# First feed-forward unit prepared inside the attention's last batch, halves of a batch in turned order

## Chip, core and metric

The kernel runs on one core of a Trainium2 chip, as one launch. The metric is device time in microseconds, the median over several runs. The engines are TensorE (PE, with its weight loads PEld), VectorE (DVE), ScalarE (ACT), GpSimd (POOL) and SyncE (SP, which here issues nearly all transfers).

## What is computed

One transformer block with adaptive layer norm on 8 batches of 1024 tokens of width 256, in fp32. From a conditioning vector come six modulations per batch (shift, scale and gate for each half of the block). Cut to what matters:

```
h = layernorm(x) * (1 + ca) + sa
x = x + ga * attention(h)          # 64-token windows every 128 tokens; token 0 attends to the whole batch
h = layernorm(x) * (1 + cb) + sb
x = x + gb * ffn(h)                # up to 1024 with sign(w1)*mean|w1|, GELU, down to 256 with sign(w2)*mean|w2|
```

Token 0 of each batch has a global attention of its own. Its eight rows (one per batch) are finished together, after the last batch.

## The kernel before

**Two blocks.** `phase_a` is the attention, `phase_b` the feed-forward. Each is one block of the program with a queue of instructions per engine, written out by hand as `iteration(b, par)`. An engine works through its own queue strictly in the order written, and semaphores tie the queues together. The second block starts on every engine only when all engines have come to the end of the first.

**Attention.** It runs over 8 batches, with one iteration more (b = 8) for what is left of batch 7. In each iteration an engine mixes the current batch b, the rest of batch b-1 and the start of batch b+1. The scores go in four steps m = 0 to 3: `scores` (PE), `shift_scores` (DVE: row maximum, subtract), `exponentials` (ACT), `invert_sums` (DVE: row sums, reciprocal), `turn_probs` (PE transposes), `copy_turned` (ACT) and `mix` (PE). `take_context` (DVE) scales with the inverse sums, `window_out` (PE) projects, `gate_out` (DVE) and `add_out` (POOL) add the result to x, and SP stores it (`store_win` for the tokens in windows, `store_rest` for the others) in the DRAM tensor `x1_between`.

**The bank ring.** Most PE results of the attention go through two PSUM banks that are used in turn, in an order fixed by `RING`. A use waits until the use two places earlier has been taken out. In the last batch the extra use `A2` follows, for the mean of |w2|.

**Work of the last batch (b = 7).** The last iterations also prepare the feed-forward weights: `mean_w1` and `magnitudes_w2` on DVE, the signs on ACT, `mean_w2` on PE (into ring use `A2`, taken by DVE in `take_mean_w2`). The global tokens are finished there too: `global_totals` and `global_values` on PE in iteration 7, `take_global_values`, `global_out` and `finish_tokens` in iteration 8. Afterwards SP stores the eight token rows over row 0 of each batch in `x1_between`.

**Hand-over.** When the token rows have landed, SP loads the first two feed-forward units of 512 tokens (batch 0, both halves) into `x_pair`. DVE takes statistics and normalises the first one (`first_unit_statistics`, `normalise_first_unit`), with the inverse root on POOL between the two. Then the first block ends.

**Feed-forward.** 16 units of 512 tokens. For one unit: statistics and normalisation (DVE, POOL), `turn_x` (PE transposes), `modulate` (ACT: the rounded part `h_hi` and the full value `h_new`), `low_h` (POOL: `h_lo`, the remainder), `up` (PE, 8 groups of 4 matmuls), GELU (ACT), `low_activation` (DVE), `down` (PE), `scale_result` (DVE), `add_result` (POOL), store (SP). A unit's preparation runs one unit ahead. That of unit 0 has nothing before it: its transposes, modulation and split stand at the start of the second block, in front of the first `up`.

The order of DVE in iteration 7 matters for the change. It was:

```
shift_scores(b, 1); take_context(b - 1, 1 - par, 1); take_turn(b, par)
mean_w1(); invert_sums(b, 1); gate_out(b - 1, 1 - par, 0)
shift_scores(b, 2); take_mix(b); spread_sums(); magnitudes_w2(); invert_sums(b, 2)
shift_scores(b, 3); take_context(b, par, 0); take_flip(b); modulate_mix(); invert_sums(b, 3)
gate_out(b - 1, 1 - par, 1)
```

Of the kernel before, what the change touches and what calls it, by code (L numbers as in the profile page):

```python
# [5 lines left out]
ALU = mybir.AluOpType  # L6
# [33 lines left out]
RING_LAG = {"V0": 0, "V1": 0, "I0": 0, "F": 0, "I1": -1, "W0": -1, "W1": -1}  # L40
RING_BEFORE = 22
# [26 lines left out]
def ring_uses(it):  # L68

    if it < 0:  # L70
        return list(RING_FIRST)
    uses = [n for n in RING if 0 <= it + RING_LAG.get(n, 1) < NB]
    return uses + ["A2"] if it == NB - 1 else uses


def ring_use(name, b):


    it = b if name == "A2" else b - RING_LAG.get(name, 1)
# [8 lines left out]
def adaln_block(nc, x, wq, bq, wk, bk, wv, bv, wo, bo, w1, w1t, b1, w2t, b2, ct, wmod, wkt, ident_in, hmask_in, out):  # L88
# [3 lines left out]
    with ExitStack() as ctx:  # L92
# [11 lines left out]
        h_full = sb("h_full", [P, EC, L])  # L104
        first = FirstUnit(sb, sem)
# [7 lines left out]
        phase_a(nc, psum, ident, modt, neg_half, x_pair, h_full, first, ffn, x1_stored, x_in_loaded,  # L113
                x, wq, bq, wk, bk, wv, bv, wo, bo, w1, w1t, b1, w2t, b2, ct, wmod, wkt, ident_in, hmask_in, gates, x1)
        phase_b(nc, psum, ident, modt, neg_half, x_pair, h_full, first, ffn, x1_stored, x_in_loaded, gates, x1, out)
# [12 lines left out]
class FirstUnit:  # L128


    def __init__(self, sb, sem):
# [9 lines left out]
        self.xn_ready = sem("f_xn_ready")  # L141

# [6 lines left out]
def phase_a(nc, psum, ident, modt, neg_half, x_pair, h_full, first, ffn, x1_stored, x_in_loaded,  # L149
            x, wq, bq, wk, bk, wv, bv, wo, bo, w1, w1t, b1, w2t, b2, ct, wmod, wkt, ident_in, hmask_in, gates, x1):  # L150
    with ExitStack() as ctx:
# [30 lines left out]
        x_n = sb("x_n", [P, 2, 8, E])  # L182
# [5 lines left out]
        h_hi = sb("h_hi", [P, EC, HALF], F32R)  # L188
        h_lo = sb("h_lo", [P, EC, HALF], F32R)
# [57 lines left out]
        x_n_first = h_full[:, 0, :].rearrange("p (t e) -> p t e", e=E)  # L247
# [102 lines left out]
        def _(sp):  # L350
# [38 lines left out]

            load_x_ln(0, 0)  # L390
# [19 lines left out]
            def iteration(b, par):  # L410
# [5 lines left out]
                if known_from(b, 1) and known_below(b, NB):  # L416
# [13 lines left out]
            sp.wait_ge(g_taken, G_OUT)  # L430
            sp.dma_start(x1[:, 0, :], g_x_again[:]).then_inc(g_stored, 16)
            sp.wait_ge(g_stored, 16)
            sp.wait_ge(x1_stored, 16 * X1_STORES)
            for half in range(2):
                sp.wait_ge(xn_ready[half], NB)
            for v in range(2):
                sp.dma_start(x_pair[:, TT * v:TT * (v + 1), :], ffn_units(x1)[v]).then_inc(x_in_loaded[v], 16)

        @block.tensor
        def _(pe):  # L440
# [259 lines left out]

            def iteration(b, par):
# [1124 lines left out]
```

## Time and profile before

| what | value |
|---|---|
| median of 3 runs | 618.43 us (617.16 to 618.53) |
| profiled execution, its own time | 622.26 us |
| its span, first to last instruction | 620.4 us |
| mean granted TensorE clock over the span | 0.961 of full |
| busy share: PE / PEld / DVE / ACT / POOL | 89 / 76 / 71 / 60 / 47 % |
| last attention matmul ends, first `up` matmul starts | 333.4 us, 355.4 us |

Busy shares are averages over two very different stages: the attention up to about 337 us and the feed-forward from about 350 us. A change to the seam between the two is read at the seam.

### The profile page before, as it was taken

The page shows a single profiled execution, that of the slowest core. Times are in us where ns is not written, and L with a number is a line of the kernel's source. Part 1 is how long each engine was busy: PE and PEld are TensorE (multiplying, and loading weights), DVE is VectorE, ACT ScalarE, POOL GpSimd, SP SyncE. Part 2 cuts the span into 40 slices and gives each one's busy share as a digit, 9 for nine tenths or more (in the row PEclk, how much of TensorE's full clock was granted, in tenths as well). Part 3 has the DMA queues.
Part 4 walks back from the last instruction along what each step waited for, and adds up shares of the span by engine and source line. Part 5 has one row for each costly group of instructions (what it writes and reads, how often), then busy time and mean ns, then how long its engine had stood idle before and what let it go on. Part 6 is the DMA issues. An engine that isn't in the chain of part 4 may idle for free. (4 is left out here: it accounts for less than half of the span.)

```text
span 620.4 us, 14471 instructions
## 1 busy us (share of the span) xinstructions
PE 550.0 (89%) x5168; PEld 468.9 (76%) x5168; DVE 440.4 (71%) x1057; ACT 372.4 (60%) x588; POOL 293.8 (47%) x269
## 2 busy tenths in 40 slices
PE   2596999997999999999884279999999999999997
PEld 2475787875778787878762158999999999999997
DVE  2729796867578686856952378888888888888863
ACT  2325795764758586765720285777776677766650
POOL 0500535363244536352441345666666666666642
PEclk9977999998999999999987599999999999999999
DMA  9702041433406159231321211222222222222111
GB/s 220 183 2 79 3 134 48 119 97 93 123 1 166 48 142 285 64 83 52 95 51 53 85 43 42 78 78 76 76 76 76 76 76 76 76 76 76 35 35 68
DMA packets 52201, 52.22 MB, mean 84 GB/s; under 512 B 3608, under 2 KB 51376, under 8 KB 52152
## 3 DMA queue, kind: packets, MB, share of 16 engines
q1 hardware_dynamic: 49800, 50.06, 28.0%
q10 hardware_dynamic: 2352, 1.47, 1.1%
q8 instruction: 35, 0.57, 0.4%
q14 instruction: 14, 0.11, 0.1%
HBM read 34.72 MB, written 16.79 MB: 83 GB/s over the span
## 5 line engine op out<-in xcount | busy, mean ns | idle before, releaser
L1607 PE MATMUL bank<-signs,act_hi 128*128 128x256 f32 x512 | 124.0, 281 | 0.5 <-DVE act_lo L1705 0.4
L1607 PE MATMUL bank<-signs,act_lo 128*128 128x256 f32 x512 | 123.9, 281 | 0.0
L1648 ACT ACTIVATE bank<-bank,ffn_small 128x512 f32<-128x512 f32 x128 | 95.1, 754 | 38.8 <-PE bank L1595 38.8
L1595 PE MATMUL bank<-f_h_hi,signs 128*128 128x512 f32 x256 | 104.9, 410 | 6.0 <-POOL f_h_lo L1748 3.5
L1705 DVE TENSOR_TENSOR act_lo<-bank,act_hi 128x512 fp32r<-128x512 f32 x128 | 86.8, 690 | 30.2 <-ACT bank L1648 28.0
L1595 PE MATMUL bank<-f_h_lo,signs 128*128 128x512 f32 x256 | 101.9, 398 | 0.0
L1607 PEld LDWEIGHTS bank<-signs,act_hi 128*128 128x128 f32 x512 | 96.5, 188 | 3.9 <-DVE act_lo L1705 1.2
L1607 PEld LDWEIGHTS bank<-signs,act_lo 128*128 128x128 f32 x512 | 96.5, 188 | 2.5
L1000 DVE TENSOR_REDUCE row_sum<-prob 128x16 f32<-128x1024 f32 x32 | 39.0, 1219 | 46.3 <-ACT prob L862 46.3
L1646 ACT ACTIVATE act_hi<-bank,ffn_small 128x512 fp32r<-128x512 f32 x64 | 50.2, 784 | 34.1 <-PE bank L1595 34.1
L879 ACT COPY prob_t<-bank 128x512 f32<-128x512 f32 x64 | 34.6, 590 | 57.9 <-PE bank L520 57.8
L1771 POOL TENSOR_TENSOR y<-y,y_tmp 128x256 f32<-128x256 f32 x64 | 47.4, 741 | 33.8 <-DVE y_tmp L1714 33.8
L1703 DVE CAST act_hi<-bank 128x512 fp32r<-128x512 f32 x64 | 43.7, 683 | 24.7 <-ACT bank L1648 24.7
L1595 PEld LDWEIGHTS bank<-f_h_hi,signs 128*128 128x128 f32 x256 | 48.8, 191 | 15.4 <-issue 5.7
L1377 POOL TENSOR_TENSOR rstd<-var_eps,neg_half 128x4 f32<-128x4 f32 x16 | 16.5, 1034 | 82.1 <-DVE var_eps L1027 82.1
L1595 PEld LDWEIGHTS bank<-f_h_lo,signs 128*128 128x128 f32 x256 | 48.9, 191 | 8.3
L1395 POOL TENSOR_TENSOR h_lo<-h_full,h_hi 128x512 fp32r<-128x512 f32 x16 | 20.7, 1298 | 67.0 <-ACT h_full L812 66.6
L1764 POOL TENSOR_TENSOR y<-x_pair,out_bias 128x1024 f32<-128x1024 f32 x16 | 38.4, 2402 | 25.8 <-DMA out<-y 25.7
L1748 POOL TENSOR_TENSOR f_h_lo<-f_h_new,f_h_hi 128x512 fp32r<-128x512 f32 x32 | 41.3, 1292 | 9.6 <-ACT f_h_hi L1635 9.5
L1634 ACT ACTIVATE f_h_new<-bank,f_mod_now 128x512 f32<-128x512 f32 x32 | 24.9, 777 | 32.0 <-PE bank L1582 32.0
L991 DVE TENSOR_TENSOR prob<-bank,row_max 128x512 f32<-128x512 f32 x64 | 41.2, 685 | 2.7
L520 PE MATMUL bank<-ident,prob 128*128 128x128 f32 x256 | 36.2, 287 | 4.4 <-issue 4.4
(175 smaller groups left out, 1216.6 us busy)
## 6 DMA issues: line engine op xcount, KB each, us to landing
x_pair<-x_between SPq DMA_DIRECT2D x16, 512.0 KB, 3.9
out<-y SPq DMA_DIRECT2D x15, 512.0 KB, 2.9
x_pair<-in_x SPq DMA_DIRECT2D x24, 256.0 KB, 4.0
x_win<-in_x SPq DMA_DIRECT2D x16, 256.0 KB, 4.1
x_between<-x_win SPq DMA_DIRECT2D x16, 256.0 KB
x_rest<-in_x SPq DMA_DIRECT2D x8, 256.0 KB
x_between<-x_rest SPq DMA_DIRECT2D x8, 256.0 KB
f_gate_now<-gates_between SPq DMA_DIRECT2D x16, 128.0 KB, 3.7
```

What stands on the lines that cost most here:

```text
L520: done = nc.tensor.transpose(turned[j2][:, p * P:(p + 1) * P], prob[:, m % 2, at:at + P], ident[:])
L991: done = nc.vector.tensor_tensor(prob[:, m % 2, j2 * 512:(j2 + 1) * 512].rearrange("q (s k) -> q s k", k=WIN), rows[j2], row_max[:, j2, :] ...
L1000: nc.vector.reduce_sum(row_sum[:, c, m % 2, :], prob[:, m % 2, :].rearrange("q (s k) -> q s k", k=WIN), AX).then_inc(dve_step, 1)
L1595: done = nc.tensor.matmul(hidden[f % 4][:], w1_sign[:, e, f * P:(f + 1) * P], h[:, par, e, :], start=e == 0 and h is h_hi, stop=e == EC - ...
L1607: done = nc.tensor.matmul(result[t % 2][:, 0:E], a[:, par, f, t * P:(t + 1) * P], w2_sign[:, f, :], start=f == 0 and a is act_hi, stop=f = ...
L1646: nc.scalar.activation(act_hi[:, par, f, :], bank, ACT.Gelu, scale=alpha1[:, f:f + 1], bias=bias1[:, f:f + 1])
L1648: nc.scalar.activation(bank, bank, ACT.Gelu, scale=alpha1[:, f:f + 1], bias=bias1[:, f:f + 1]).then_inc(gelu_done, 1)
L1703: nc.vector.tensor_copy(act_hi[:, par, f, :], bank).then_inc(f_step, 1)
L1705: nc.vector.tensor_tensor(act_lo[:, par, f, :], bank, act_hi[:, par, f, :].bitcast(F32), ALU.subtract).then_inc(act_lo_ready, 1)
L1748: nc.gpsimd.tensor_tensor(h_lo[:, par, c, :], h_new[:, c, :], h_hi[:, par, c, :].bitcast(F32), ALU.subtract).then_inc(f_h_lo_ready, 1)
L1764: nc.gpsimd.tensor_tensor(y[:, par, :, :], x_in[:, par, :, :], out_bias[:].unsqueeze(1).broadcast_to([P, TT, E]), ALU.add).then_inc(y_star ...
L1771: nc.gpsimd.tensor_tensor(y[:, par, t, :], y[:, par, t, :], y_tmp[:, t % 2, :], ALU.add).then_inc(y_ready, 1)
```

## The change

The feed-forward takes the two halves of a batch in turned order: `unit_at(v, par)` makes unit 0 the second half of batch 0, which holds no token 0, and unit 1 the first half. Thus the first unit's rows are complete in DRAM long before the attention ends. They are now loaded by SP in iteration 7, behind that batch's own loads. DVE takes the statistics in iteration 7 before `mean_w1`, and normalises after `magnitudes_w2`; POOL forms the inverse root between the two. PE transposes at the end of iteration 7 into two new ring uses `T0` and `T1`, ACT modulates there and POOL splits. `h_hi` and `h_lo` of the attention are reused for it and now live outside both blocks. Also: `take_mean_w2` moves from iteration 8 to the end of iteration 7, `take_global_values` to the front of iteration 8, and `global_out` in front of the last `mix`. SP now stores the token rows, waits for them and loads the second unit before the last `store_win`. The second block starts with `up` of unit 0.

```diff
+RING_LAST = ["A2", "T0", "T1"]
...
+def unit_at(v, par):
+    return v + 1 - 2 * par
...
 # SP
+            def load_unit(v):
+                for half in range(2):
+                    sp.wait_ge(xn_ready[half], NB)
+                sp.dma_start(x_pair[:, TT * v:TT * (v + 1), :], ffn_units(x1)[unit_at(v, v)]).then_inc(x_in_loaded[v], 16)
...
                     load_rows(b, par)
                     load_gate(b, par)
+                if isinstance(b, int) and b == NB - 1:
+                    load_unit(0)
...
+                if isinstance(b, int) and b == NB:
+                    sp.wait_ge(g_taken, G_OUT)
+                    sp.dma_start(x1[:, 0, :], g_x_again[:]).then_inc(g_stored, 16)
+                    sp.wait_ge(g_stored, 16)
+                    load_unit(1)
                 if known_from(b, 1):
                     store_win(b - 1, 1 - par)
             batches(sp, iteration)
-            sp.wait_ge(g_taken, G_OUT)
-            sp.dma_start(x1[:, 0, :], g_x_again[:]).then_inc(g_stored, 16)
-            sp.wait_ge(g_stored, 16)
-            sp.wait_ge(x1_stored, 16 * X1_STORES)
-            for half in range(2):
-                sp.wait_ge(xn_ready[half], NB)
-            for v in range(2):
-                sp.dma_start(x_pair[:, TT * v:TT * (v + 1), :], ffn_units(x1)[v]).then_inc(x_in_loaded[v], 16)
...
 # PE
+            def turn_first_unit(c):
+                bank = ring_bank(f"T{c}", NB - 1)
+                pe.wait_ge(first.xn_ready, 1)
+                for t in range(TT):
+                    done = nc.tensor.transpose(bank[:, t * P:(t + 1) * P], ffn_rows.x_n[:, t, c * P:(c + 1) * P], ident[:])
+                done.then_inc(stage_full, 1)
...
                 if prev:
                     turn_inverse(b - 1, 1)
-                    mix(b - 1, 3, 1 - par)
                 if isinstance(b, int) and b == NB:
                     global_out()
+                if prev:
+                    mix(b - 1, 3, 1 - par)
...
                 if last:
                     global_values()
+                    turn_first_unit(0)
+                    turn_first_unit(1)
...
 # ACT
+            def modulate_first_unit(c):
+                bank, free = filled(f"T{c}", NB - 1)
+                shift, scale = modt[:, SB, c, 0:1], modt[:, CB, c, 0:1]
+                nc.scalar.activation(h_hi[:, c, :], bank[:], ACT.Identity, scale=scale,
+                                     bias=shift).then_inc(first.h_hi_ready, 1)
+                nc.scalar.activation(ffn_rows.h_new[:, c, :], bank[:], ACT.Identity, scale=scale, bias=shift).then_inc(free, 1)
...
                 if nxt:
                     take_queries(b + 1, 1)
+                if last:
+                    modulate_first_unit(0)
+                    modulate_first_unit(1)
...
 # DVE
+                if isinstance(b, int) and b == NB:
+                    take_global_values()
                 if prev:
                     take_context(b - 1, 1 - par, 1)
                 if cur:
                     take_turn(b, par)
                 if isinstance(b, int) and b == NB:
-                    take_mean_w2()
-                    take_global_values()
+                    finish_tokens()
                     gate_out(b - 1, 1 - par, 0)
-                    finish_tokens()
                 if after:
                     statistics(b + 2, 0)
                 if last:
+                    first_unit_statistics()
                     mean_w1()
...
                     spread_sums()
                     magnitudes_w2()
+                    normalise_first_unit()
...
                     gate_out(b - 1, 1 - par, 1)
+                if last:
+                    take_mean_w2()
...
             batches(dve, iteration)
-            first_unit_statistics()
-            normalise_first_unit()
...
 # POOL
+                if last:
+                    power_first_unit()
                 if cur:
                     spread_inverse(b, 0)
...
                     add_out(b - 1, 1 - par, 1)
+                if last:
+                    low_first_unit(0)
+                    low_first_unit(1)
...
 # feed-forward: preparation of unit 0 taken out
-            turn_x(0, 0)
-            turn_x(0, 1)
...
-            modulate(0, 0, 0)
-            modulate(0, 0, 1)
...
-            pick_modulation(0, 0, 0)
...
-            low_h(0, 0, 0)
-            low_h(0, 0, 1)
```

## Rows read from the trace of the kernel before

**Rows 1.** Busy time by stretch: each engine's busy us (instructions), clock, DMA share, GB/s
```profile
295.00:319.00 24.00, 20.46 (x253) 16.73 (x253) 23.34 (x38) 13.10 (x19) 8.90 (x6) 0.93 0.25 60
319.00:334.00 15.00, 12.10 (x112) 9.39 (x111) 4.36 (x10) 1.66 (x3) 5.12 (x4) 0.89 0.28 71
334.00:355.40 21.40, 1.94 (x8) 1.57 (x9) 6.28 (x26) 4.07 (x5) 4.92 (x5) 0.60 0.29 87
```

**Rows 2.** Timeline of SP, hand-over and last batch: start, us, line, transfer
```profile
301.20 0.36 SPq L364 DMA_DIRECT2D gate_now<-gates_between  x1
...
336.31 1.30 SPq L370 DMA_DIRECT2D x_between<-x_win  x2
337.66 0.79 SPq L431 DMA_DIRECT2D x_between<-g_x_again  x1
341.27 0.97 SPq L437 DMA_DIRECT2D x_pair<-x_between  x2
```

**Rows 3.** Timeline at the hand-over, VectorE and GpSimd: start, us, [idle before <-releaser]
```profile
335.02 1.26 POOL L1426 TENSOR_TENSOR x_win<-x_win,attn_tmp 128x512 f32<-128x512 f32 x1 [1.40 <-DVE attn_tmp L1065]
345.17 1.40 DVE L1225 BATCH_NORM_STATS2 stats<-x_pair 128x6 f32<-128x256 f32 x4 [10.23 <-DMA x_pair<-x_between]
347.27 1.02 POOL L1467 TENSOR_TENSOR rstd<-var_eps,neg_half 128x4 f32<-128x4 f32 x1 [10.99 <-DVE var_eps L1232]
348.33 1.38 DVE L1237 TENSOR_SCALAR h_full<-x_pair,mean_var,rstd 128x256 f32<-128x256 f32 x4 [1.13 <-POOL rstd L1467]
```

**Rows 4.** Timeline of TensorE, last batch to the first feed-forward matmul
```profile
305.01 1.13 PE L548 MATMUL bank<-ident,inv_wide 128*128 128x128 f32 x8
...
310.60 1.89 PE L558 MATMUL bank<-w_o,ctx_full 128*128 128x256 f32 x8
314.44 5.41 PE L698 MATMUL bank<-raw,ones 128*128 128x256 f32 x16 [1.95 <-DVE g_mix L1104]
...
323.65 1.09 PE L538 MATMUL bank<-prob_t,v_diag 128*32 128x64 f32 x32
...
327.95 5.41 PE L558 MATMUL bank<-w_o,ctx_full 128*128 128x256 f32 x16
350.03 1.94 PE L1582 MATMUL bank<-ident,h_full 128*128 128x128 f32 x8 [16.68 <-PEq L151]
355.43 0.76 PE L1595 MATMUL bank<-f_h_hi,signs 128*128 128x512 f32 x1 [3.46 <-POOL f_h_lo L1748]
```

**Rows 5.** Timeline of VectorE in the last batch and behind it
```profile
299.51 0.41 DVE L1093 COPY g_prob_t<-bank 128x256 f32<-128x256 f32 x1
299.84 2.27 DVE L1208 TENSOR_REDUCE w_sum<-raw 128x8 f32<-128x2048 f32 x1
...
314.21 0.18 DVE L1104 COPY g_mix<-bank 128x32 f32<-128x32 f32 x1
...
324.85 0.69 DVE L1057 TENSOR_TENSOR ctx_full<-bank,inv_t 128x512 f32<-128x512 f32 x1 [6.13 <-PE bank L538]
...
333.93 0.41 DVE L1203 TENSOR_TENSOR g_x_again<-g_x_again,g_add 8x256 f32<-8x256 f32 x1
```

**Rows 6.** Busy time by stretches of 1 us, columns as in rows 1
```profile
304.00:305.00 1.00, 1.00 (x14) 0.88 (x9) 1.00 (x3) 0.26 (x1) 1.00 (x2) 1.00 0.34 100
...
315.00:316.00 1.00, 1.00 (x4) 0.82 (x3) 0.93 (x4) 0.00 (x0) 0.00 (x0) 0.50 0.00 0
...
318.00:319.00 1.00, 1.00 (x6) 0.90 (x5) 0.72 (x2) 0.00 (x0) 0.74 (x1) 1.00 0.00 0
...
344.00:345.00 1.00, 0.00 (x0) 0.00 (x0) 0.00 (x0) 0.00 (x0) 0.00 (x0) 0.50 1.08 380
```

**Rows 7.** Timeline of ScalarE, last batch and first unit
```profile
322.42 1.07 ACT L879 COPY prob_t<-bank 128x512 f32<-128x512 f32 x2 [7.64 <-PE bank L520]
...
351.16 0.78 ACT L1634 ACTIVATE f_h_new<-bank,f_mod_now 128x512 f32<-128x512 f32 x1 [26.82 <-PE bank L1582]
...
353.16 0.78 ACT L1635 ACTIVATE f_h_hi<-bank,f_mod_now 128x512 fp32r<-128x512 f32 x1
```

More of the change, by code:

```diff
@@ L104, in adaln_block @@
         h_full = sb("h_full", [P, EC, L])
+        h_hi = sb("h_hi", [P, EC, HALF], F32R)
+        h_lo = sb("h_lo", [P, EC, HALF], F32R)
         first = FirstUnit(sb, sem)
@@ L111, in adaln_block @@
         psum = [ctx.enter_context(nc.psum_tensor(f"bank{i}", [P, 512], F32)) for i in range(8)]
-        phase_a(nc, psum, ident, modt, neg_half, x_pair, h_full, first, ffn, x1_stored, x_in_loaded,
+        phase_a(nc, psum, ident, modt, neg_half, x_pair, h_full, h_hi, h_lo, first, ffn, x1_stored, x_in_loaded,
                 x, wq, bq, wk, bk, wv, bv, wo, bo, w1, w1t, b1, w2t, b2, ct, wmod, wkt, ident_in, hmask_in, gates, x1)
-        phase_b(nc, psum, ident, modt, neg_half, x_pair, h_full, first, ffn, x1_stored, x_in_loaded, gates, x1, out)
+        phase_b(nc, psum, ident, modt, neg_half, x_pair, h_full, h_hi, h_lo, first, ffn, x1_stored, x_in_loaded, gates, x1, out)
 class FfnWeights:
@@ L141, in __init__, with phase_a @@
         self.xn_ready = sem("f_xn_ready")
+        self.h_hi_ready = sem("f_h_hi_ready")
+        self.h_lo_ready = sem("f_h_lo_ready")
+class FfnRows:
+    def __init__(self, h_full):
+        self.x_n = h_full[:, 0, :].rearrange("p (t e) -> p t e", e=E)
+        self.h_new = h_full[:, 1, :].rearrange("p (c n) -> p c n", c=EC)
 def ffn_units(dram):
     return dram.rearrange("b (u t p) e -> (b u) p t e", p=P, t=TT)
-def phase_a(nc, psum, ident, modt, neg_half, x_pair, h_full, first, ffn, x1_stored, x_in_loaded,
+def unit_at(v, par):
+    return v + 1 - 2 * par
+def phase_a(nc, psum, ident, modt, neg_half, x_pair, h_full, h_hi, h_lo, first, ffn, x1_stored, x_in_loaded,
             x, wq, bq, wk, bk, wv, bv, wo, bo, w1, w1t, b1, w2t, b2, ct, wmod, wkt, ident_in, hmask_in, gates, x1):
@@ L1426, in add_out, with power_first_unit, low_first_unit @@
                 nc.gpsimd.tensor_tensor(part, part, attn_tmp[:, two, :], ALU.add).then_inc(win_added, 1)
+            def power_first_unit():
+                pool.wait_ge(first.stats_ready, 1)
+                nc.gpsimd.tensor_tensor(first.rstd, first.var_eps, neg_half[:], ALU.pow).then_inc(first.rstd_ready, 1)
+            def low_first_unit(c):
+                n, bank, nth = ring_use(f"T{c}", NB - 1)
+                pool.wait_ge(stage_free[bank], nth)
+                nc.gpsimd.tensor_tensor(h_lo[:, c, :], ffn_rows.h_new[:, c, :], h_hi[:, c, :].bitcast(F32),
+                                        ALU.subtract).then_inc(first.h_lo_ready, 1)
             def iteration(b, par):
                 cur, prev, nxt = known_below(b, NB), known_from(b, 1), known_below(b, NB - 1)
+                last = isinstance(b, int) and b == NB - 1
                 if prev:
@@ L1465, in _, with phase_b @@
             batches(pool, iteration)
-            pool.wait_ge(first.stats_ready, 1)
-            nc.gpsimd.tensor_tensor(first.rstd, first.var_eps, neg_half[:], ALU.pow).then_inc(first.rstd_ready, 1)
-def phase_b(nc, psum, ident, modt, neg_half, x_pair, h_full, first, ffn, x1_stored, x_in_loaded, gates, x1, out):
+def phase_b(nc, psum, ident, modt, neg_half, x_pair, h_full, h_hi, h_lo, first, ffn, x1_stored, x_in_loaded, gates, x1, out):
     units = NB * L // TOK
@@ L1509, in phase_b @@
         f_turned_full = sem("f_turned_full")
-        f_h_hi_ready = sem("f_h_hi_ready")
-        f_h_lo_ready = sem("f_h_lo_ready")
+        f_h_hi_ready, f_h_lo_ready = first.h_hi_ready, first.h_lo_ready
         hidden_full = sem("hidden_full")
@@ L1595, in up @@
                         done = nc.tensor.matmul(hidden[f % 4][:], w1_sign[:, e, f * P:(f + 1) * P],
-                                                h[:, par, e, :], start=e == 0 and h is h_hi,
+                                                h[par][:, e, :], start=e == 0 and h is h_hi,
                                                 stop=e == EC - 1 and h is h_lo)
```

40 lines of the change are left out of this document (20 added, 20 removed).

## Prediction

> **What bounds the kernel now.** I read the busy time by stretch first. The change touches only the last attention batch and the seam behind it, and the three stretches there have three different limits. From 295 to 319 us VectorE is busy 23.34 of 24.00 us: it sets the pace of the last batch. From 319 to 334 us TensorE leads with 12.10 of 15.00. From 334 to 355.4 us nothing leads: TensorE works 1.94 of 21.40 us, and the engines wait for one another [rows 1].
>
> Then the timelines of SP, VectorE and GpSimd over the seam, to see which wait ends last. The last window store ends at 337.61. The token rows go out at 337.66, SP waits for their landing, and issues the two units' loads at 341.27, 3.6 us later [rows 2]. The first unit lands at 345.17 (3.9 us after its issue), its statistics release GpSimd's power at 347.27, normalisation runs from 348.33 to 349.71 [rows 3]. All engines then cross into the second block; transposes, modulation and split follow, and the first `up` starts at 355.43, released by the split [rows 4]. One chain with no second work beside it: 355.43 - 337.66 = 17.8 us. That is what there is to win. Last I read VectorE's order in the last batch, because the new work goes there [rows 5].
>
> **The change, part by part.**
>
> *Removed from the seam.* Load, statistics, power, normalisation, transposes, modulation and split of unit 0. Had this cost nothing elsewhere, the block would end behind the last store, at 337.61, and `up` would start some 0.4 us later (the second block's first transposes began at 350.03 [rows 4], 0.3 us after the 349.71 above): at 338.0, a gain of 17.4 us.
>
> *Added: a wait on VectorE, in the middle of its busiest stretch.* VectorE is to start the first unit's statistics when `take_turn` ends, at 299.51 + 0.41 = 299.9 [rows 5]. SP issues that load only behind the batch's own loads, whose last ends at 301.20 + 0.36 = 301.56 [rows 2]. So VectorE waits for a transfer that is issued 1.7 us after the wait begins. Alone it would land 3.9 us later, at 305.5. But the transfers ahead of it are still moving data between 304 and 305 us, at a DMA share of 0.34 [rows 6]; 512 KB at the 380 GB/s of this load's twin [rows 6] take 1.4 us, and some 0.5 us for the receipt puts it at 306.2. I take 306.2: a wait of 6.3 us, with bounds 305.5 and 307.5 (3 us after the queue ran empty). Behind it on VectorE stand `mean_w1`, the sums of step 1, `gate_out`, and then the scores of steps 2 and 3. GpSimd's `spread_inverse`, TensorE's `turn_inverse` (305.01 before [rows 4]) and all that follows wait for these.
>
> The Trainium skill, "DMA: Bandwidth & Descriptors", section Rules for kernel authors, tells to issue a load early, compute, and wait late; here the wait precedes the issue, so the rule speaks against this placing. Its section Latency and other measured facts gives a fixed cost of about 2 us, and its section Where 436 GB/s comes from that rate; an estimate by that page would be 3.2 us from issue to landing, a wait of 4.9 us, and a total 1.4 us lower than mine. The row of this load, 3.9 us, stands against it, and the sum goes by the row.
>
> *Added: statistics and normalisation on VectorE.* From landing to power it was 347.27 - 345.17 = 2.1 us, the normalisation 1.38 [rows 3]; the power itself (1.02) now has `mean_w1` (2.27) and more beside it, so it is covered. The normalisation may run beside GpSimd's long add to `x_rest`; I take 1.4, at most 2.8. Up to `take_flip`, which starts at 314.21 [rows 5], VectorE is late by 6.3 + 2.1 + 1.4 = 9.8 us. `take_flip` frees the bank for `mean_w2`, which waited for just that [rows 4]. So `mean_w2` starts at 314.44 + 9.8 = 324.2 and, at its 5.41 us, ends at 329.65. It could take 16 x 0.236 = 3.8 us at the full clock (eight like it took 1.89 [rows 4]) or 7.6 at half.
>
> *Added: TensorE and ScalarE between `mean_w2` and the last `mix`.* The transposes into T0 come where those of step 3 stood; ScalarE's copy of these began 322.42 - 319.85 = 2.57 us after `mean_w2` [rows 4, 7]. So ScalarE gets T0 at 332.2. It then has four operations ahead of its copy; the same four ran from 351.16 to 353.94 [rows 7], 2.8 us. The copy, 1.07, ends at 336.1. `mix` of step 3 starts at 336.15 instead of 323.65: 12.5 us late. `turn_probs` of step 3 stands behind T1 on TensorE and is hidden by those four operations.
>
> *Moved: `take_global_values`, `global_out`, `take_mean_w2`.* Before, 4.3 us lay between that `mix` and the last `window_out` (327.95), since VectorE did the token values first. Now only `take_context` lies there: it began 1.2 us after `mix` and took 0.69 [rows 4, 5]. `window_out` starts at 338.1. Its 16 matmuls took 5.41 us right after a gap; with TensorE busy before them I take 3.8, at most 7.6 at half clock. End 341.9; last `gate_out` (0.7) and `add_out` (1.26 [rows 3]) make the window rows ready at 344.0.
>
> *Moved: the token rows' store, in front of the last window store.* `finish_tokens` follows `take_context` (end 338.05): three operations like the last, 0.41 [rows 5], 1.3 in all, plus 0.8 for GpSimd adds at that time (0 to 1.3). The store goes at 340.2, lands 3.6 later, at 343.8; the second unit's load takes SP 0.5; the last window store, queued behind that wait, 1.3 [rows 2]: 345.6. So the block ends at 345.6 by this chain (345.3 by the window rows), and `up` starts 0.4 later, at 346.0: 9.4 us earlier than 355.43.
>
> *The second unit.* It lands at 343.8 + 3.9 = 347.7; statistics and power give 350.8. Its normalisation came 4.6 us after the first `up`, so 350.6 now: 0.2 late, with what it moves 0.4 (0 to 1).
>
> *Costed at nothing.* At 1.26 for 128x512 [rows 3], GpSimd's splits cost 1.3 each and its window add 2.5; the second split follows ScalarE's last operation at 335.0, so all end at 338.8, some 1.2 us before the first half of `window_out` (338.1 + 1.9) lets `gate_out` use them. Without that cover it would cost up to 2.5 us. SP's load stands before a store that waits for GpSimd's adds anyway. The turned order adds address arithmetic on SP, which waits most of the time. `take_mean_w2` fills idle time. GELU's table load is covered by the first `up`.
>
> Sum: 17.4 - 9.8 (VectorE) - 2.7 (ScalarE before `mix`) + 4.5 (shorter path from `mix` to the window rows) - 0.4 (second unit) = 9.0. The profiled execution, 622.26 us with a span of 620.4, would come to 613.3 and 611.4. It lies 0.6% above the median of the runs, so for the median: 618.43 - 9.0 = 609.4 us.
>
> **Rivals.**
>
> *The wait on VectorE is hidden after all.* Then 6.3 us come back: 603.1. For it: only that the rows lie in DRAM early. Against: the order of SP's queue, and VectorE with 0.66 us of slack in 24. Chance 0.06.
>
> *The block's end waits for transfers under way.* Then it ends when the last window store has landed, some 3.6 us later: 613. The seam before can't exclude it, since nothing was under way when the block ended. Chance 0.12.
>
> *TensorE stays at half clock (the slower side).* TensorE is left idle from about 306, behind its last transposes of step 1, until `turn_inverse`, 8.4 us late, at 313.4. A gap of 1.95 us before `mean_w2` was followed by a granted 0.50 (1.2 GHz) at 315 to 316, and the full clock was back by 318 [rows 4, 6]. If the new, longer gap and the waits behind it hold 1.2 GHz until the block's end, `mean_w2` costs 2.2 more, `window_out` 3.8, and the two mixes, the token values and T0 about 1 each: 10. The matmuls of steps 2 and 3 and the `window_out` of batch 6 would also end some 3.5 us after `take_flip`. Together 13.5: 622.9, slower by 0.7%. It decides from 9 us on, two thirds of the stretch. Against it: the cold spell in these rows ended within 3.6 us of work. Chance 0.06. The Trainium skill, "TensorE: Matmul & The Clock Gate", section on HAM oscillation, tells of a kernel in which every wait for data left the next burst cold: this rival's mechanism. The trace agrees as to the fall, but not as to a clock that stays down.
>
> **How the numbers follow.** The forecast has 0.76, with its own range of 605 to 613.5: late landing and a slow normalisation (-2.7), half clock in `mean_w2` (-2.2) or a part of `window_out`, against a full clock in `mean_w2` (+1.6) and an early landing (+0.7). With the rivals near it the 8-in-10 range is 604.5 to 614. Within 0.3% (616.6 to 620.3, about what can be told from no change) lie the worst sums and a half-clock rival half come true: 0.06. Slower: 0.06. Faster: 0.88.
>
> **What would show it.** VectorE idle some 6 us before the first unit's `bn_stats`, released by the load; TensorE idle from about 306 to 313 with a clock of 0.50 behind it; `mean_w2` near 324; copy of step 3 near 335; first `up` near 346, with a block end behind SP's window store. I am wrong if VectorE doesn't wait there, if `mean_w2` moves by far less than 9 us, or if `up` does not start when the block does.

## The result and the profile after

The changed kernel takes 615.69 us in the median of 20 runs (609.57 to 617.70), the kernel before 617.12 in 20 beside them (614.36 to 622.32). The two medians lie 1.4 us apart; the ratio of the two sets of runs, which is not that of their medians, is 0.9942, with a 95% interval of 0.9916 to 0.9967. That is 3.6 us: faster, but by little. The forecast was 609.4, with a range of 604.5 to 614.0. The sign was right, the size was not. In a later session the same kernel had a ratio of 0.9895 (0.9854 to 0.9937); why the two differ is the first thing to clear up.

The runs of either kernel spread over 8 us, more than the change is worth. The profiled execution of the changed kernel took 611.24 us, its span is 609.2; the first trace of before came from one of the longest executions, 622.26. These are two stretches of the start by busy time, ahead of everything that the change touches, in the first trace of the kernel before (columns as in rows 1):

```profile
30.00:46.00 16.00, 15.12 (x99) 11.93 (x101) 3.79 (x20) 4.16 (x6) 1.21 (x2) 0.79 0.03 10
46.00:64.00 18.00, 13.01 (x141) 10.98 (x141) 15.84 (x49) 10.25 (x22) 1.54 (x2) 0.81 0.26 69
```

And the same stretches of the changed kernel:

```profile
30.00:46.00 16.00, 12.69 (x113) 9.53 (x112) 6.92 (x27) 6.30 (x11) 1.21 (x2) 1.00 0.04 13
46.00:64.00 18.00, 16.19 (x182) 14.10 (x182) 16.66 (x48) 11.82 (x23) 6.43 (x7) 0.81 0.29 68
```

From 30 to 46 us the first was granted 0.79 of the full clock, the second 1.00, in the same code: TensorE worked at 1.2 GHz for about 7 us in one and not at all in the other. The copy into `g_prob_t`, the last VectorE operation ahead of the new work, then ends at 299.9 us in the one and at 294.25 in the other. So 5.7 of the 11.2 us between the two spans have nothing to do with the change. From here on I count from the end of that copy.

The seam in the changed kernel, VectorE's timeline, answers to rows 3 and 5:

```profile
293.83 0.42 DVE L1138 COPY g_prob_t<-bank 128x256 f32<-128x256 f32 x1
301.37 1.40 DVE L1270 BATCH_NORM_STATS2 stats<-x_pair 128x6 f32<-128x256 f32 x4 [7.12 <-DMA x_pair<-x_between]
...
313.20 3.41 DVE L1282 TENSOR_SCALAR h_full<-x_pair,mean_var,rstd 128x256 f32<-128x256 f32 x4
...
321.00 0.18 DVE L1149 COPY g_mix<-bank 128x32 f32<-128x32 f32 x1
...
332.54 0.69 DVE L1102 TENSOR_TENSOR ctx_full<-bank,inv_t 128x512 f32<-128x512 f32 x1 [4.29 <-PE bank L561]
```

VectorE waits 7.12 us for the load. `take_flip` (the copy to `g_mix`) comes 26.75 us after the copy into `g_prob_t`; before it was 14.29 [rows 5]. SP's timeline shows why, and answers to rows 2:

```profile
295.54 0.36 SPq L382 DMA_DIRECT2D gate_now<-gates_between  x1
296.01 0.39 SPq L412 DMA_DIRECT2D x_pair<-x_between  x1
...
334.72 0.32 SPq L454 DMA_DIRECT2D x_between<-g_x_again  x1
336.04 0.41 SPq L412 DMA_DIRECT2D x_pair<-x_between  x1
339.16 1.31 SPq L388 DMA_DIRECT2D x_between<-x_win  x2
```

The load is issued at 296.01, 1.76 us after VectorE began to wait for it, and lands 5.4 us later, behind the batch's own loads. TensorE's timeline, which answers to rows 4:

```profile
298.38 1.09 PE L543 MATMUL bank<-ident,prob 128*128 128x128 f32 x8
308.47 2.05 PE L571 MATMUL bank<-ident,inv_wide 128*128 128x128 f32 x8 [9.00 <-POOL inv_wide L1433]
...
321.23 3.72 PE L721 MATMUL bank<-raw,ones 128*128 128x256 f32 x16 [2.64 <-DVE g_mix L1149]
...
331.33 1.09 PE L561 MATMUL bank<-prob_t,v_diag 128*32 128x64 f32 x32 [0.18 <-ACT prob_t L921]
333.38 3.69 PE L581 MATMUL bank<-w_o,ctx_full 128*128 128x256 f32 x16 [0.95 <-DVE ctx_full L1102]
341.32 0.76 PE L1659 MATMUL bank<-h_hi,signs 128*128 128x512 f32 x1 [4.26 <-PEq L171]
```

TensorE has nothing to do for 9.0 us, and its next 8 matmuls take 2.05 us where they took 1.13 [rows 4]. `up` starts the moment the block does, 47.07 us after the copy instead of 55.51. Behind it, however, the way to the end takes 609.2 - 341.3 = 267.9 us, where it took 620.4 - 355.4 = 265.0. The busy time of the last batch and of that last stretch, and under them the last stretch of the kernel before:

```profile
294.20:321.00 26.80, 15.40 (x170) 12.53 (x162) 19.44 (x34) 7.98 (x10) 9.14 (x6) 0.75 0.23 55
...
341.30:609.20 267.90, 258.93 (x1656) 232.62 (x1656) 207.42 (x481) 175.53 (x253) 159.98 (x157) 0.98 0.21 68
```

```profile
355.40:620.40 265.00, 256.90 (x1656) 230.81 (x1656) 203.07 (x471) 174.31 (x252) 159.81 (x157) 0.99 0.20 67
```

VectorE, which had 0.66 us of slack in 24 [rows 1], now has 7.36 in 26.8, nearly all of it the wait; and the clock there is 0.75. In the last stretch VectorE is 4.35 us busier than it was (207.42 against 203.07). The second unit's statistics, 1.40 us, now lie in it; the two timelines at 345 us show the other 2.9, VectorE and then GpSimd:

```profile
345.53 4.31 DVE L1750 TENSOR_SCALAR h_full<-x_pair,mean_var,rstd 128x256 f32<-128x256 f32 x4
```

```profile
345.69 0.83 POOL L1817 TENSOR_TENSOR out_scale<-ffn_small,f_gate_now 128x256 f32<-128x256 f32 x1 [1.40 <-DMA f_gate_now<-gates_between]
346.49 0.78 POOL L1819 TENSOR_TENSOR out_bias<-ffn_small,f_gate_now 128x256 f32<-128x256 f32 x1
347.35 2.34 POOL L1824 TENSOR_TENSOR y<-x_pair,out_bias 128x1024 f32<-128x1024 f32 x1
```

In the kernel before, the same add and the same normalisation:

```profile
357.73 2.39 POOL L1764 TENSOR_TENSOR y<-x_pair,out_bias 128x1024 f32<-128x1024 f32 x1
360.06 1.37 DVE L1689 TENSOR_SCALAR h_full<-x_pair,mean_var,rstd 128x256 f32<-128x256 f32 x4
```

The second unit's normalisation takes 4.31 us for what took 1.37. It ends at 349.84, when GpSimd's add ends (349.69). Before, GpSimd started these three operations behind its splits of unit 0, without a wait for the gates, and was done (360.12) as the normalisation began. Now it waits for the gates, and starts 0.16 us after VectorE.

### The profile page after: what moved, and what is told of

It reads as the page before. It is cut to its first block and busy times, and to the rows that moved or that the text cites. A ratio compares the mean times of both kernels' runs of the same rounds, so it can differ in the third digit from the quotient of the medians.

```text
span 609.2 us, 14451 instructions
## 1 busy us (share of the span) xinstructions
PE 546.9 (90%) x5168; PEld 467.2 (77%) x5168; DVE 445.3 (73%) x1056; ACT 371.8 (61%) x588; POOL 293.8 (48%) x269
## 5 line engine op out<-in xcount | busy, mean ns | idle before, releaser
L1659 PE MATMUL bank<-h_hi,signs 128*128 128x512 f32 x128 | 54.3, 424 | 4.3 <-PEq L171 4.3
L1659 PE MATMUL bank<-f_h_hi,signs 128*128 128x512 f32 x128 | 51.7, 404 | 1.7 <-DVE act_lo L1766 1.1
L1659 PE MATMUL bank<-h_lo,signs 128*128 128x512 f32 x128 | 52.2, 408 | 0.0
L1659 PE MATMUL bank<-f_h_lo,signs 128*128 128x512 f32 x128 | 50.5, 395 | 0.0
L1030 DVE TENSOR_REDUCE row_max<-bank 128x8 f32<-128x512 f32 x64 | 39.9, 665 | 0.0
L581 PE MATMUL bank<-w_o,ctx_full 128*128 128x256 f32 x128 | 31.5, 390 | 6.7 <-ACT h_full L846 5.7
```

Of the source, the lines that this page charges most:

```text
L1030: done = nc.vector.reduce_max(row_max[:, j2, :], rows[j2], AX)
L1659: done = nc.tensor.matmul(hidden[f % 4][:], w1_sign[:, e, f * P:(f + 1) * P], h[par][:, e, :], start=e == 0 and h is h_hi, stop=e == EC - ...
```

## The experiments

Times from the end of the copy into `g_prob_t`, and from the first `up` to the end, in one trace of each run. The first column dates the copy itself. What the engines compute ahead of it is the same code in all of them but one (the filled start); in the early load and the kernels with all three edits, SP's load is also issued some 8 us ahead of it. No ratio is given where there was a single run.

| trace | copy ends | `take_flip` | `mean_w2` starts, takes | first `up` | from there to the end | ratio to before (95%) |
|---|---|---|---|---|---|---|
| before, first trace | 299.92 | 14.29 | 14.52, 5.41 | 55.51 | 265.0 | |
| before, second trace | 299.99 | 14.29 | 14.52, 5.41 | 53.23 | 265.0 | |
| changed, first trace | 294.25 | 26.75 | 26.98, 3.72 | 47.07 | 267.9 | 0.994 (0.992 to 0.997) |
| changed, second trace | 295.13 | 27.60 | 27.83, 3.72 | 47.92 | 268.3 | |
| changed, third trace | 293.62 | 26.64 | 26.88, 3.72 | 46.97 | 265.1 | 0.990 (0.985 to 0.994) |
| early load | 294.39 | 19.54 | 19.77, 6.27 | 42.41 | 265.1 | 0.981 (0.976 to 0.987) |
| second unit normalised first | 299.72 | 26.40 | 26.63, 3.72 | 46.73 | 265.5 | 0.989 (0.984 to 0.994) |
| first unit normalised early | 299.31 | 24.88 | 26.56, 3.62 | 46.55 | 267.6 | |
| all three | 293.96 | 17.51 | 19.60, 3.62 | 39.60 | 264.3 | 0.977 (0.972 to 0.982) |
| all three, again | 300.38 | 17.48 | 19.47, 3.62 | 39.46 | 265.4 | 0.974 (0.968 to 0.979) |
| all three, pause filled | 297.39 | 17.49 | 17.73, 5.41 | 39.51 | 264.7 | 0.970 (0.966 to 0.975) |
| start filled | 298.45 | 26.37 | 26.60, 3.72 | 46.69 | 267.7 | 0.989 (0.986 to 0.993) |
| change with the old order | 300.45 | 26.67 | 26.91, 3.72 | 52.52 | 267.2 | 1.000 (0.996 to 1.003) |
| before with the new order | 299.99 | 14.28 | 14.52, 5.41 | 50.79 | 265.8 | 0.995 (0.991 to 0.998) |

### Both kernels once more

No edit.

> The kernel before, unchanged, once more, for a second trace. Theory A (the seam carries the change, and what differs between executions of one kernel is how long TensorE is granted 1.2 GHz): from the end of the copy into g_prob_t to the first up matmul again 55.4 to 56.6 us (55.5 in the first trace), while the time of that copy itself, 299.9 us from the start in the first trace, is several us earlier, since that execution was slow, with less time at half clock ahead of it. Theory B (the gap of 5.7 us between the two traces ahead of the last batch comes from the change): the copy ends at 299.9 again, within 1 us.

> The changed kernel, unchanged, once more, for a second trace. Theory A: from the end of the copy into g_prob_t (294.2 us in the first trace) to the first up matmul again about 47.1 us, within 1 us, and from there to the end again about 267.9 us, within 1.5 us; the copy itself lies anywhere from 292 to 300 us, by the time at half clock ahead of it. Theory B: the copy ends at 294.2 again, within 1 us, and the spread between executions comes from the seam or from the feed-forward.

```profile
328.02 3.72 PE L558 MATMUL bank<-w_o,ctx_full 128*128 128x256 f32 x16
```

Both theories missed something. The copy ended at 299.99 and at 295.13, as the first traces had it; that spoke for theory B. The seam of the kernel before was 53.23, outside what theory A had: its last `window_out`, shown here, took 3.72 us at the full clock, where the first trace has 5.41 [rows 4]. B fell with the next kernels: the copy ended at 299.72 with an edit in the feed-forward alone, and at 299.31, 300.45 and 300.38 in three others that have the changed kernel's start. One of them, all three edits, traced twice as it was, has both: 293.96 and 300.38. Where the copy ends late, the clock was at half from 34 or 35 to 41 or 42 us; where it ends before 296, it wasn't. Ahead of the copy TensorE was at 1.2 GHz for 10 us in all in each of the five early traces, and for 20.5 in each of the seven late ones; the two that end between, at 297.39 and 298.45, have 13.7 and 17.1.

### The changed kernel in one session with the kernel before

No edit; for the shares of early and late starts.

> The changed kernel, unchanged, timed in the same chip session as the kernel before, for the shares of the two groups. If execution for execution of the same group the change is worth 5.5 us (about 616.6 to 611.2 in the one, 622.1 to 616.2 in the other), the ratio lies at 0.991 where both kernels fall into the groups equally often, and nearer to 1 only where this one falls into the slower group more often. Rival (the slower group is a property of the changed kernel): at least half of its runs lie at 614.5 or above, and fewer than a quarter of those of the kernel before lie above 619.

The rival fell: none of its 6 runs lay at 614.5 or above, while 6 of 13 of the kernel before lay above 619. In the first measurement it had been 13 of 20 and 4 of 20. So the share of late starts changes from session to session for both kernels. By groups, cut where the first measurement's times have a gap (at 614 and at 619): medians 616.76 and 611.24 in the early ones, 622.15 and 616.04 in the late ones, a gain of 5.5 and 6.1 us. No trace shows the kernel before with an early start, so for it the groups rest on times; for the changed kernel each run's mean granted clock parts them too, 0.969 to 0.977 below 614 and 0.961 to 0.967 above. The ratio of 0.9942 holds less because the changed kernel happened to start late more often. Why the clock falls at the start of one execution and not of another was not found.

### The load at the front of SP's last batch

```diff
             def iteration(b, par):
+                if isinstance(b, int) and b == NB - 1:
+                    load_unit(0)
                 if known_from(b, 1):
                     store_rest(b - 1)
...
                     load_gate(b, par)
-                if isinstance(b, int) and b == NB - 1:
-                    load_unit(0)
```

> The first unit's load goes to the front of SP's iteration of the last batch, ahead of that batch's own stores and loads. Theory A (the wait on VectorE costs what it lasts): the 7.1 us that VectorE waited for the load are gone, TensorE's 9.0 us without work too, and the first up comes 40 us after the copy into g_prob_t instead of 47; ratio to the kernel before 0.983 (0.978 to 0.988) where the change as made has 0.994. Rival (the wait is paid elsewhere: another chain, such as the token rows or the last batch's own loads, ends just behind it): less than 3 us of it come back, ratio 0.990 to 0.995.

```profile
294.31 1.39 DVE L1270 BATCH_NORM_STATS2 stats<-x_pair 128x6 f32<-128x256 f32 x4
```

The wait is gone: VectorE takes the statistics as the copy ends, at 294.39. `take_flip` comes 7.2 us earlier, as theory A has it; the ratio falls to 0.981, 0.8 to 1.3% below the change as made. Yet the first `up` comes only 4.7 us earlier, between theory and rival; the way to the end is 265.1, as in the third trace of the change. TensorE's timeline shows where 2.5 us went:

```profile
306.99 1.89 PE L581 MATMUL bank<-w_o,ctx_full 128*128 128x256 f32 x8
314.16 6.27 PE L721 MATMUL bank<-raw,ones 128*128 128x256 f32 x16 [5.28 <-DVE g_mix L1149]
```

TensorE now has its pause right ahead of `mean_w2`, 5.28 us, and `mean_w2` runs mostly at 1.2 GHz: 6.27 us instead of 3.72.

### The second unit normalised ahead of the first `low_activation`

```diff
+                first = isinstance(v, int) and v == 0
                 for f in range(FC):
+                    if f == 0 and first:
+                        pick_modulation(v + 1, 1 - par, batch + 1 if par else batch)
+                        normalise(v + 1, 1 - par)
                     if cur:
                         low_activation(v, par, f)
...
-                    if f == 0 and nxt:
+                    if f == 0 and nxt and not first:
                         pick_modulation(v + 1, 1 - par, batch + 1 if par else batch)
-                    if f == 0 and nxt:
+                    if f == 0 and nxt and not first:
                         normalise(v + 1, 1 - par)
```

> In the feed-forward's first unit VectorE normalises the second unit before the first low_activation, not behind it, so ahead of GpSimd's start_y. Theory A (the 4.31 us of that normalisation come from GpSimd's start_y beside it, since GpSimd now waits for the gates until then): it takes about 1.4 us, TensorE's 2.2 us wait for it goes, and from the first up to the end it is 265 us instead of 267.9; ratio to the kernel before 0.990 (0.986 to 0.994). Rival (the 2.9 us come from the TensorE clock that stays at 1.2 GHz longer after the shorter pause): the normalisation is fast, but the way from the first up to the end stays above 267 us and the ratio at 0.994.

```profile
349.46 1.38 DVE L1750 TENSOR_SCALAR h_full<-x_pair,mean_var,rstd 128x256 f32<-128x256 f32 x4 [1.06 <-POOL rstd L1808]
```

Ahead of GpSimd's first operation (350.99 in this trace) it takes 1.38 us, and the way to the end 265.5: theory A. By groups of the start (three runs in each) the edit gains 2.0 us: medians 609.22 and 614.04, against 611.24 and 616.04 in the first measurement of the change. The third trace of the unedited change bears it out:

```profile
344.80 2.20 DVE L1750 TENSOR_SCALAR h_full<-x_pair,mean_var,rstd 128x256 f32<-128x256 f32 x4
```

There GpSimd began 0.46 us after VectorE instead of 0.16, the normalisation took 2.20 us, and the way to the end 265.1. A few tenths go with some 3 us or nothing. That trace also has less time at half clock around the block's start and behind it (3.4 us, 10.2 in the first trace), so it alone doesn't part the two causes. The edited kernel speaks for the normalisation: 6.8 us of half clock there, and still 265.5.

### The first unit normalised behind `mean_w1`

```diff
                     first_unit_statistics()
                     mean_w1()
+                    normalise_first_unit()
...
                     magnitudes_w2()
-                    normalise_first_unit()
```

> VectorE normalises the first unit right behind mean_w1, not behind magnitudes_w2. Theory (its 3.41 us come from GpSimd's add to x_rest, which runs at that time): there GpSimd has nothing to do, so it takes 1.4 us, and take_flip comes 24.7 us after the copy into g_prob_t instead of 26.7 to 27.6. Rival (it is slow by itself when it reads x_pair beside the transfers of that time): it stays above 2.5 us and take_flip does not move.

GpSimd's add in the changed kernel, where VectorE's normalisation ran from 313.20 to 316.61, and that normalisation in the edited one:

```profile
311.00 4.48 POOL L1456 TENSOR_TENSOR x_rest<-x_rest,gated_bias 128x1024 f32<-128x1024 f32 x1
```

```profile
310.93 1.38 DVE L1282 TENSOR_SCALAR h_full<-x_pair,mean_var,rstd 128x256 f32<-128x256 f32 x4
```

And TensorE in the edited one:

```profile
323.90 2.13 PE L581 MATMUL bank<-w_o,ctx_full 128*128 128x256 f32 x8
325.87 3.62 PE L721 MATMUL bank<-raw,ones 128*128 128x256 f32 x16
```

The normalisation takes 1.38 us and `take_flip` comes at 24.88: the theory, on both. But `mean_w2` no longer waits for it. It starts 1.7 us later, behind the `window_out` of batch 6, which TensorE reaches late: its clock was at half from 307 to 324 us. First `up` at 46.55: most of the 2 us is lost there.

### All three edits

The three edits above together; run twice, the second time as it was.

> The three edits together: the first unit's load at the front of SP's last batch, its normalisation behind mean_w1, and the second unit's normalisation ahead of the first low_activation. Theory (three separate costs, which add): take_flip 17.6 us after the copy into g_prob_t (19.5 with the early load alone), first up 40.4 us after it, 265.2 us from there to the end; ratio to the kernel before 0.978 (0.972 to 0.984). Rival (the early load has uncovered another limit, and the 2 us of the normalisation are lost in it): first up stays at 42 us or later, ratio 0.981 to 0.985.

> The three edits together once more, in the same chip session as the run with TensorE's pause filled. First up 39.6 us after the copy into g_prob_t, ratio to the kernel before 0.977 within 0.005.

Ratios 0.977 and 0.974, first `up` at 39.60 and 39.46: the theory, on both, the time some 0.8 us ahead of it. Here too TensorE has taken over ahead of `mean_w2`: 2.0 to 2.1 us lie between `take_flip` and its start.

### All three, with TensorE's pause filled

```diff
                     turn_probs(b, 1)
+                if last:
+                    pe.wait_ge(turned_copied, pair(b, 1) + 1)
+                    for _ in range(8):
+                        nc.tensor.matmul(turned[0][:, 0:P], ident[:], ident[:], start=True, stop=True)
```

> All three edits, and 8 matmuls of the identity added on TensorE in its pause of the last batch, behind the copy of step 1, whose results nothing reads (in the trace of the three edits TensorE paused 3.1 us there, was granted 1.2 GHz from 302 to 313 us, and mean_w2 started 2.1 us after take_flip had freed its bank, behind a window_out of 2.55 us). Theory (TensorE's clock has taken over from VectorE as the limit of that stretch): the clock stays at 2.4 GHz, mean_w2 starts within 0.4 us of take_flip, the first up comes about 37.8 us after the copy into g_prob_t instead of 39.6. Rival (the clock falls all the same, since the added work is too little, or VectorE stays the limit): first up at 39 us or later.

```profile
315.12 5.41 PE L721 MATMUL bank<-raw,ones 128*128 128x256 f32 x16 [1.95 <-DVE g_mix L1153]
```

The theory was half right: the clock stayed up until then, and `mean_w2` starts 0.24 us after `take_flip`. But TensorE, quicker, waited 1.95 us for `take_flip`, its clock fell during `mean_w2`, and that took 5.41 instead of 3.62, the same pause and the same time as in the kernel before [rows 4]: first `up` at 39.51, no gain there. The ratio of 0.970 is the lowest measured, 0.003 below the same session's 0.974, within the intervals.

### The start filled

```diff
+            def fill(bank, n):
+                for _ in range(n):
+                    nc.tensor.matmul(bank[:, 0:P], ident[:], ident[:], start=True, stop=True)
...
             global_queries()
+            fill(score[1], 4)
...
             global_scores(0, 0)
+            pe.wait_ge(g_taken, G_KEYS)
+            fill(mixed, 10)
             global_hop(0)
+            fill(mixed, 3)
             global_hop_back(0)
```

> The changed kernel with 17 matmuls of the identity added on TensorE in three pauses of the start (after the token queries, before and after the first global hop), whose results nothing reads. Theory (the two groups of times, some 5 us apart, come from TensorE's clock, which falls in those pauses in one execution and not in another): with the pauses filled the copy into g_prob_t ends at 295 us or earlier in the trace and the runs no longer fall into two groups: all within 3 us, near 610 to 612. Rival (the two groups come from elsewhere): the copy still ends at 294 in some and 299.7 in other executions, and the runs still spread over 6 us or more, with the added matmuls' own 1 to 3 us on top.

Neither. Eight runs from 610.4 to 614.9 show no gap, but spread over 4.5 us, not 3; and in the trace, from the longest of the eight, the copy ends at 298.45, with the half clock now at 54 to 65 us. There the filling moved the slow stretch and did not end it. The ratio, 0.989, is that of the unedited change in the same session (0.990).

### The change with the old order of the token work, and the order alone

On TensorE and then on VectorE, for iteration 8 of the changed kernel (`take_mean_w2` and SP's order stay as the change has them):

```diff
+                if prev:
+                    mix(b - 1, 3, 1 - par)
                 if isinstance(b, int) and b == NB:
                     global_out()
-                if prev:
-                    mix(b - 1, 3, 1 - par)
...
+                if prev:
+                    take_context(b - 1, 1 - par, 1)
+                if cur:
+                    take_turn(b, par)
                 if isinstance(b, int) and b == NB:
                     take_global_values()
-                if prev:
-                    take_context(b - 1, 1 - par, 1)
-                if cur:
-                    take_turn(b, par)
-                if isinstance(b, int) and b == NB:
+                    gate_out(b - 1, 1 - par, 0)
                     finish_tokens()
-                    gate_out(b - 1, 1 - par, 0)
```

> The changed kernel with only the order of the token work set back: take_global_values behind take_context on VectorE, global_out behind the last mix on TensorE, finish_tokens behind the first gate_out. Theory (the reordering takes the token work out of the path from the last mix to the last window store; of the 4.5 us in my sum 1.6 were for the clock): the last window_out starts 3.4 us or more after the end of the last take_context (0.2 us in the changed kernel), and the first up comes 49.5 to 51 us after the copy into g_prob_t instead of 47.1. Rival (the token work is hidden behind window_out anyway): less than 1 us of difference.

VectorE's `take_context`, then TensorE:

```profile
338.66 0.69 DVE L1102 TENSOR_TENSOR ctx_full<-bank,inv_t 128x512 f32<-128x512 f32 x1 [6.69 <-PE bank L561]
```

```profile
340.46 1.87 PE L712 MATMUL bank<-w_o,g_ctx 128*8 128x256 f32 x4 [1.92 <-DVE g_ctx L1237]
342.27 5.69 PE L581 MATMUL bank<-w_o,ctx_full 128*128 128x256 f32 x16
...
352.97 0.64 PE L1658 MATMUL bank<-h_hi,signs 128*128 128x512 f32 x1 [5.01 <-PEq L171]
```

First `up` at 52.52, 4.6 to 5.5 us later than with the new order, and a ratio of 1.000 (0.996 to 1.003). `window_out` starts 2.9 us after `take_context` instead of 0.2, and, mostly at half clock (339 to 346 us), takes 5.69 us instead of 3.69. So the theory held in kind, and both its numbers (3.4; 49.5 to 51) were missed. The 2.0 us of the clock are from one trace; the two of the kernel before differ in the same place by 1.7. SP's new order adds nothing here: the last window store goes at 350.81, its rows are ready at 350.78. Then the opposite, the new order in the kernel before, whose first unit is still prepared at the seam:

> The kernel before with only the order of the token work changed as in the change: take_mean_w2 at the end of the last batch, take_global_values and finish_tokens ahead of where they stood on VectorE, global_out ahead of the last mix on TensorE. The first unit is still prepared behind the token rows. Theory (what the changed kernel gains is this order; the first unit's preparation inside the last batch costs there what it saves behind it): first up 48 to 50.5 us after the copy into g_prob_t (55.5 and 53.2 in the two traces of the kernel before), ratio to the kernel before 0.990 to 0.994, as the whole change. Rival (the order pays only together with the new work): first up at 52.5 us or later, ratio 0.998 to 1.002.

```profile
325.98 3.69 PE L558 MATMUL bank<-w_o,ctx_full 128*128 128x256 f32 x16 [0.97 <-DVE ctx_full L1058]
345.39 1.94 PE L1585 MATMUL bank<-ident,h_full 128*128 128x128 f32 x8 [15.71 <-PEq L151]
350.78 0.77 PE L1598 MATMUL bank<-f_h_hi,signs 128*128 128x512 f32 x1 [3.45 <-POOL f_h_lo L1751]
```

First `up` at 50.79, just outside the theory's span, and a ratio of 0.995 (0.991 to 0.998), at its edge. The two point the same way, but 0.995 and 0.994 don't compare as they stand, since the second has the many late starts. By groups (the runs taken together for this kernel part at 617 and at 620) the order alone gains 4.7 us in the early and 3.7 in the late ones, the whole change 5.5 and 6.1. From the copy to the end it takes 316.6 us in its trace, the kernel before 320.5 and 318.2, the changed kernel 315.0, 316.2 and 312.1, and the change with the old order 319.7. So most of what the change gains is the order of the token work. The preparation of the first unit in the last batch, as placed, gains nothing that can be measured without that order, and with it some 1 to 2 us; no run compares these two side by side.

## Why the prediction was right and wrong

What failed is the size. The sum had a gain of 9.0 us where the groups of the start show 5.5 to 6.1: it had two normalisations beside GpSimd too cheap and credited a clock that the change doesn't give. And it had no term for a start that differs from execution to execution.

**The seam.** 55.51 - 47.07 = 8.4 us in the two first traces, against 9.4 in my sum. The parts:

| term, us | predicted | first traces |
|---|---|---|
| wait on VectorE | 6.3 | 7.1 |
| statistics | 2.1 | 2.0 |
| normalisation of the first unit | 1.4 | 3.4 |
| `take_flip` late, in all | 9.8 | 12.5 |
| `mean_w2` | 5.4 | 3.7 |
| from `mean_w2` to `mix`, more than before | 2.7 | 2.6 |
| from `mix` to the last window store, less than before | 4.5 | 4.8 |
| from the last window store to `up` | 0.4 | 0.9 |
| second unit | 0.4 | 2.9 (0.1 in the third trace) |
| in all | 9.0 | 5.5 |

The last column adds up from the 17.4 of the seam: 17.4 - 12.5 + 1.7 (`mean_w2` shorter) - 2.6 + 4.8 - 0.5 (`up` later) - 2.9 = 5.4, and 5.5 from the traces themselves.

**Right.** The wait on VectorE, its place, cause and size; the pause and half clock of TensorE behind it; ScalarE's share; the shorter path behind `mix`. That path came out at its size by the other of the two chains: I had the token rows land 3.6 us behind their store and end the block, but SP went on 1.3 us after it (334.72 to 336.04), and the last window store waited for its own rows. The early load shows that the wait is the largest of the costs that were taken out one by one. The hidden-wait rival fell. So did the one by which the block's end waits for transfers: SP issued the last store until 340.47, and `up` started 0.9 us later. TensorE's clock came back before `mean_w2`, so the slower rival did not happen as a whole; but it was at half for 14 us in the last batch, and in four of the experiments it, not VectorE, set when `mean_w2` started or ended.

**Wrong: "the second unit", 0.4 (0 to 1).** It was 2.9 in the first trace, 3.3 in the second and 0.1 in the third. I followed when the second unit would land and be normalised, but not what GpSimd would do beside it: its operations on the gates had moved from ahead of the normalisation onto it. For the first unit I had named this neighbour (1.4, at most 2.8), and the normalisation took 3.4.

**Wrong: the trace of before as the measure of `window_out`.** Its 5.41 us were half clock, as 3.72 in the second trace shows. I credited 1.6 us of the gain to a clock that a trace of the same kernel has by itself: its seam is 53.23, and 5.3 to 6.3 us is what the change takes from it.

**Wrong: the range.** Executions of the same code part by 5 us before the last batch begins. I carried a difference between two traces over to a median and let the range speak of the seam alone. By groups of the start the gain is 5.5 to 6.1 instead of 9.0. Taken from the 617.12 of the kernel before, that would have been some 611.3, inside the range; 13 late starts in 20 runs, against 4 of 20, put the median at 615.69.

**Not seen: what the gain is made of.** In my sum the seam gave 17.4, the last batch took most of it, and the new order was a term of 4.5 among others. With the old order the change is worth nothing (1.000), and the order alone is worth most of it (3.7 to 4.7 of 5.5 to 6.1 us).

The Trainium skill, "DMA: Bandwidth & Descriptors", section Rules for kernel authors, has a load issued early and waited for late. The runs agree: at the front of SP's batch the same load costs VectorE nothing, and the ratio falls from 0.990 or 0.994 to 0.981. The estimate of 3.2 us from issue to landing that I drew from that page's figures does not hold here: the load's twin took 3.9 us [rows 2, 3], and the load 5.4 us behind the batch's own.

## What to carry to other kernels

Work that is moved out of an idle seam into a stretch where one engine has no slack is paid for there; ask first whether its inputs are there when that engine reaches it, and issue their load ahead of the transfers of that stretch. When a wait is removed, list what each engine will now do at the same time, since two operations that used to follow each other may meet. Before a difference between two traces is turned into a forecast, take a second trace of the same kernel and count from an event just ahead of the change.

## What the runs showed of the hardware

VectorE's `tensor_scalar` on rows in SBUF (0.41 us each) can be held up by a GpSimd operation beside it. In the first unit's normalisation, begun 2.2 us into GpSimd's add of 4.48 us, the first of four took 2.44 us, ended 0.16 us after the add, and the other three took 0.40 each. In the second unit's, one of four took 2.50 us, and the four ended 0.15 us after GpSimd's add of 2.34 us; with GpSimd starting 0.3 us later the four took 2.20. The Trainium skill, "SBUF — State Buffer", section Who interferes with whom, has the two share a port pair as an exclusive lock, taken by whoever starts first; the first unit's trace agrees.

TensorE's granted clock in the first 65 us differs between executions of one program: half at 34 to 41, 51 to 55 and 58 to 62 us in one trace, at 46 to 53 alone in another. It differs once more near 150 us (half for 6.8 us in the one, 3.4 in the other). By the last batch the two kinds of execution lie some 5.7 us apart (293.62 to 295.13 against 299.31 to 300.45).
